# Layer norm in three hops, clearing behind a semaphore, shorter root guess and stacking, priorities by stage

## The chip, the cores and the metric

The kernel runs on the 8 cores of one Trainium2 chip, the same program on each. Every core computes 2 of the 16 sequences and talks to no other core. The metric is the device time of the slowest core in microseconds. A core has five engines that run side by side: TensorE (PE, here also "the array"), VectorE (DVE), ScalarE (ACT), GpSimd (POOL) and SyncE (SP), which issues the transfers. Each takes its instructions strictly in its own order, and a wait on a semaphore holds back all that stands behind it on that engine.

## What is computed

A macaron layer: half a feed-forward layer, attention, half a feed-forward layer, each with a layer norm and a residual. The reference, condensed (all in float32):

```python
def layer(x):                              # x: 16 sequences x 256 tokens x 128
    x = x + 0.5 * ffn(layernorm(x))
    x = x + attention(layernorm(x))
    return x + 0.5 * ffn(layernorm(x))
def layernorm(x): return (x - mean(x)) / sqrt(var(x) + 1e-5)
def ffn(x):                                # 8 experts of 128 -> 256 -> 128, best 2 of each token, and a shared one
    scores = softmax(x @ gate_w); w, idx = top_k(scores, 2); w = w / (sum(w) + 1e-20)
    y = sum_e w_per_expert[:, e] * ((silu(x @ w_gate[e]) * (x @ w_up[e])) @ w_down[e])
    return y + (silu(x @ ws_gate) * (x @ ws_up)) @ ws_down
def attention(x):                          # 16 query heads, 4 key heads, head size 8, causal
    q, k = rotary(rms_norm(x @ Wq.T)) * q_gain, rotary(rms_norm(x @ Wk.T))
    v = (x @ Wv.T) * sigmoid(x @ Wg.T)
    a1, a2 = causal(q[:4], k[:4], v[:4]), causal(q[4:], k[4:], v[4:])      # halves of each head
    return concat(a1 - lp * a2, a1 + lp * a2) @ Wo.T
```

## The kernel before

Activations stand transposed (features on the 128 partitions, a sequence's 256 tokens in the free dimension). There are six stages: feed-forward run 0 and run 1 (sequence 0 and 1, first layer), attention 0 and 1, feed-forward run 2 and 3. An expert of a run is numbered c (0 to 35, nine for a run, the shared one first, in the last run last).

A product in float32 is made of three fast ones: every operand is split into a rounded high part and a remainder (w_hi, w_lo; x_hi, x_lo), and L1188 to L1190 issue hi*hi, lo*hi and hi*lo. ScalarE writes w_hi as each expert's weights land (split_hi, L700), VectorE w_lo (split_lo, L847). All nine experts stay in SBUF for the four runs.

An expert costs the array gate_proj and up_proj (6 matmuls of 256 columns each) and down_proj (L1257). Between them ScalarE takes silu from the gate_proj bank, VectorE multiplies with up_proj's bank (hidden, L989) and then with the token's weight of this expert (weigh_v, L998). There is one bank each for gate_proj and up_proj, so gate_proj(c) waits for silu(c-1) and up_proj(c) for hidden(c-1).

The norm l (0 and 1 for runs 0 and 1, 2 and 3 for the attentions, 4 and 5 for runs 2 and 3) has these steps: stats and moments on VectorE (L864, L871), lifted (two instructions: minus the mean, variance plus epsilon; L878, L879), power on GpSimd (rstd to the power -0.5, L642, then mean times rstd, L643), normed on ScalarE (two activations, L717), turn_x on the array (L1196), x_hi on ScalarE, x_lo on VectorE. The gate follows: logits, then a chain of small VectorE steps that ends in weights_lo, turn_w, keep_w and spread, which lay each token's weight over all partitions with the help of the tile pick.

Attention b: project, keep_qkv (qkv and squares), rotate on GpSimd, a root by a bit guess (three steps) and three Newton rounds on VectorE, scale_heads, and stacking of queries and keys into qs and ks (stack_hi and stack, L1060 to L1073). They are turned (turn_k, turn_q) and placed by ScalarE (place_k into kb, L769, place_q). 24 scores follow (L1317, with a mask L1316 for two of three), each reduced by VectorE (score_max, L1092). The maxima are stacked as further rows (shift_hi, shift), turned again (turn_q2), and 24 mixes (L1328, L1331) give the shifted scores, transposed; ScalarE exponentiates (exp, L794), GpSimd clears above the diagonal (causal), values (L1343, L1347) multiplies, keep_o, turn_o, denominators and normalise finish a quarter.

The order on each engine is not written out: plan() simulates the steps with costs in microseconds (PARTS) and earliest times (CLEARED, LOADED). At each point an engine takes, of the steps that are ready within PATIENCE, the one with the longest way to the end plus a lead: AHEAD of the stage plus PREFER of the step's name. Five work banks are dealt out in the same pass. The transfers on SyncE are in a fixed order: sequence 0, the small inputs, two experts, sequence 1, seven experts, the attention weights.

## Time and profile before

| | us |
|---|---|
| median of 3 runs | 180.85 |
| lowest and highest | 180.69, 181.17 |
| profiled execution | 180.73 |
| its span on the slowest core (core 1) | 179.0 |
| spans of the other cores | 176.8 to 178.7 |
| busy: PE, DVE, ACT, POOL | 164.5, 135.8, 94.3, 53.3 |

The time is that of the slowest core; the span is counted from a core's first to its last instruction. Of the views, the cores come first, then busy time by stretches, then the time lines of single engines. A busy array is not an array at its peak: a matmul that begins 0.12 us after the one before is at full pace, and one of the same size 0.21 us after it at half.

### The profile page before, as it was taken

The page shows a single profiled execution, that of the slowest core. Times are in us where ns is not written, and L with a number is a line of the kernel's source. Part 1 is how long each engine was busy: PE and PEld are TensorE (multiplying, and loading weights), DVE is VectorE, ACT ScalarE, POOL GpSimd, SP SyncE. Part 2 cuts the span into 40 slices and gives each one's busy share as a digit, 9 for nine tenths or more (in the row PEclk, how much of TensorE's full clock was granted, in tenths as well). Part 3 has the DMA queues.
Part 4 walks back from the last instruction along what each step waited for, and adds up shares of the span by engine and source line. Part 5 has one row for each costly group of instructions (what it writes and reads, how often), then busy time and mean ns, then how long its engine had stood idle before and what let it go on. Part 6 is the DMA issues. An engine that isn't in the chain of part 4 may idle for free.

```text
span 179.0 us, 3368 instructions; the slowest of 8 cores (176.8 to 179.0 us)
## 1 busy us (share of the span) xinstructions
PE 164.5 (92%) x1079; PEld 131.0 (73%) x1079; DVE 135.8 (76%) x427; ACT 94.3 (53%) x192; POOL 53.3 (30%) x123
## 2 busy tenths in 40 slices
PE   6429999999999988989998999999999999999992
PEld 5129898998999965445664577568768998999981
DVE  0464879864568996999996999866768989887870
ACT  3246456213942219578789667769845251362210
POOL 7979200000249202086450605725500100000000
PEclk9999999999999999999999999999999999999998
DMA  4996000000000000000000000000000000010001
GB/s 81 265 305 237 8 0 5 0 0 0 5 0 2 4 2 0 0 0 0 4 0 2 4 0 0 4 2 0 4 0 2 0 4 0 0 29 4 0 0 29
DMA packets 2688, 4.48 MB, mean 25 GB/s; under 512 B 368, under 2 KB 1520, under 8 KB 2672
## 3 DMA queue, kind: packets, MB, share of 16 engines
q1 hardware_dynamic: 2672, 4.27, 8.3%
q8 instruction: 9, 0.15, 0.4%
q14 instruction: 7, 0.06, 0.1%
HBM read 4.01 MB, written 0.26 MB: 24 GB/s over the span
## 4 chain that ended last, share of the span: by engine, by line
PE 50%; ACT 2%; DVE 1%; issue 1%; DVEq 0%; ACTq 0%
PE bank L1257 9%; PE bank L1188 6%; PE bank L1190 5%; PE bank L1189 5%; PE bank L1328 4%; PE bank L1317 4%; PE bank L1343 4%; PE bank L1316 3%; PE bank L1331 2%; PE bank L1357 2%; PE bank L1347 2%; PE bank L1225 1%; ACT kb L769 1%; PE bank L1292 1%; ACT q L777 1%
## 5 line engine op out<-in xcount | busy, mean ns | idle before, releaser
L1188 PE MATMUL bank<-x_hi,w_hi 128*128 128x256 f32 x144 | 47.9, 332 | 0.4 <-ACT act_g L746 0.4
L1189 PE MATMUL bank<-x_hi,w_lo 128*128 128x256 f32 x144 | 41.0, 285 | 0.0
L1190 PE MATMUL bank<-x_lo,w_hi 128*128 128x256 f32 x144 | 41.0, 284 | 0.0
L1257 PE MATMUL bank<-hid,w_raw 128*128 128x256 f32 x144 | 36.7, 380 | 0.2 <-DVE hid L998 0.2
L1092 DVE TENSOR_REDUCE mx<-bank 128x4 f32<-128x512 f32 x48 | 31.0, 683 | 4.3 <-PE bank L1317 4.0
L989 DVE TENSOR_TENSOR hid<-act_g,bank 128x512 f32<-128x512 f32 x36 | 24.6, 683 | 11.1 <-PE bank L1190 8.8
L684 POOL TENSOR_SCALAR_AFFINE_SELECT probs<-probs 128x256 f32<-128x256 f32 (+1 forms) x48 | 22.9, 486 | 26.4 <-ACT probs L794 25.2
L1188 PEld LDWEIGHTS bank<-x_hi,w_hi 128*128 128x128 f32 x144 | 28.0, 194 | 3.6 <-issue 1.3
L1189 PEld LDWEIGHTS bank<-x_hi,w_lo 128*128 128x128 f32 x144 | 28.1, 195 | 0.7
L1190 PEld LDWEIGHTS bank<-x_lo,w_hi 128*128 128x128 f32 x144 | 27.9, 194 | 0.0
L794 ACT ACTIVATE probs<-bank 128x512 f32<-128x512 f32 x48 | 26.4, 604 | 1.9 <-PE bank L1331 1.0
L1257 PEld LDWEIGHTS bank<-hid,w_raw 128*128 128x128 f32 x144 | 24.7, 189 | 3.1 <-DVE hid L998 0.6
L1317 PE MATMUL bank<-kb,q 128*128 128x512 f32 x48 | 23.4, 525 | 0.0
L998 DVE TENSOR_TENSOR hid<-hid,w_all 128x512 f32<-128x512 f32 x32 | 21.9, 686 | 0.6
L744 ACT ACTIVATE act_g<-bank 128x512 f32<-128x512 f32 x18 | 10.8, 602 | 19.0 <-PE bank L1190 18.9
L746 ACT ACTIVATE act_g<-bank 128x512 f32<-128x512 f32 x18 | 10.8, 597 | 18.5 <-PE bank L1190 13.2
L642 POOL TENSOR_TENSOR rstd<-rstd,minus_half 128x2 f32<-128x2 f32 x6 | 4.2, 701 | 50.1 <-DVE rstd L879 50.1
L980 DVE SCALAR_TENSOR_TENSOR act_g<-act_g,bank 128x512 f32<-128x512 f32 x18 | 12.3, 685 | 4.6 <-ACT act_g L744 4.4
L1316 PE MATMUL bank<-mask_b,ident_b 128*128 128x512 bf16 x32 | 12.3, 385 | 1.3 <-ACT kb L769 0.5
L1328 PE MATMUL bank<-q,kb 128*128 128x512 f32 x32 | 12.4, 430 | 0.4 <-ACT q L785 0.3
L1317 PEld LDWEIGHTS bank<-kb,q 128*128 128x128 f32 x48 | 9.3, 193 | 1.3 <-issue 1.1
L735 ACT COPY w_all<-bank 128x512 f32<-128x512 f32 x16 | 8.5, 595 | 3.2 <-PE bank L1225 3.2
(153 smaller groups left out, 251.6 us busy)
## 6 DMA issues: line engine op xcount, KB each, us to landing
w_raw<-in_experts_dram SPq DMA_DIRECT2D x9, 384.0 KB, 9.4
x_sb<-in_x_dram SPq DMA_DIRECT2D x2, 128.0 KB, 4.1
out_dram<-x_sb SPq DMA_DIRECT2D x2, 128.0 KB, 1.9
wa_raw<-in_att_w_dram SPq DMA_DIRECT2D x1, 176.0 KB, 10.1
small<-in_small_dram SPq DMA_DIRECT2D x1, 28.0 KB, 3.1
```

The lines of the kernel that those rows point to most:

```text
L684: g.affine_select(out=v, in_=v, compare_op=ALU.is_ge, fill=0.0, base=0, pattern=pat, channel_multiplier=-1).then_inc(causal_done, 1)
L794: read_bank(s.activation(probs[:, hp % 2, j, :], ps_of("mix", b, u)[:], ACT.Exp, scale=float(HALF) ** -0.5), "mix", b, u)
L989: v.tensor_tensor(hid[:, c % 3, :], act_g[:, c % 2, :], u_ps[:], ALU.mult).then_inc(hid_done, 1)
L998: v.tensor_tensor(hv, hv, wv, ALU.mult).then_inc(weighed_dve, 1)
L1092: read_bank(v.tensor_reduce(mx[:, b, c, half, rep, :], ps_of("scores", b, u)[:].rearrange("p (r k) -> p r k", r=KVH), AX.X, ALU.max), "sco ...
L1188: t_.matmul(o, a_hi, m_hi, start=start, stop=False)
L1189: t_.matmul(o, a_lo, m_hi, start=False, stop=False)
L1190: return t_.matmul(o, a_hi, m_lo, start=False, stop=stop)
L1257: ins = t_.matmul(y_ps[:, 0:SEQ], w_raw[:, e, 2, k], hid[:, c % 3, m], start=n == 0 and h == 0, stop=n == NE - 1 and h == 1)
L1316: t_.matmul(o, ident_b[:], mask_b[:], start=True, stop=False)
L1317: t_.matmul(o, q1[:, half, rep, qt * P:(qt + 1) * P], kb[:, b, half, :, kt * P:(kt + 1) * P], start=not diagonal, stop=True).then_inc(unit ...
L1328: ins = t_.matmul(o[:], kb[:, b, half, j, 0:P], q2[:, half, i0:i0 + 2, :], start=True, stop=True)
```

## The change

- Norm: lifted is gone. power takes the variance as it is, adds epsilon on GpSimd and raises to -0.5; normed is two VectorE instructions (minus mean, times rstd). The path is VectorE, GpSimd, VectorE.
- The six clearing steps wait on xn_done for both first tiles, and the plan puts them behind normed(1). pick is made in a step of its own, make_pick, from 0.8 us.
- The root guess multiplies the bits by -0.5 and adds the constant in one instruction, instead of a shift and a subtraction.
- Stacking a half takes 4 and 3 instructions instead of 8 and 4: both token halves of the keys, and both copies of the queries, go in one.
- PREFER has a number for each stage; many costs in PARTS, the leads, the earliest times and the warm-up (13 and 2 matmuls instead of 10 and 5) are changed. So the order differs nearly everywhere. normalise(1, .) has a further wait, for combine(0), which its place in the order already gave.

```diff
-WEIGH_BY_VECTOR = tuple(c for c in range(NE * RUNS) if ORDERS[c // NE][c % NE] != E)
+WEIGH_BY_VECTOR = (1, 2, 3, 4, 5, 6, 7, 8, 10, 11, 12, ...
-WARM_UP = (10, 5)
-PATIENCE = 0.09
+WARM_UP = (13, 2)
+WARM_MATMUL = 0.215
+PATIENCE = 0.1
-AHEAD = (-308.7, -464.8, -40.9, -35.1, -24.5, -43.8)
+AHEAD = (123.1, -155, 2.9, 8.1, -2.5, 958.3)
-    "add_att": 4.8, "add_y": 5.5, "all_odds": -1.7, ...
+    "add_att": (0, 0, 4.7, -10.3, 0, 0), "add_y": (-4.9, -4.8, 0, 0, -2.3, -28.3), ...
...
-        engine_of[key], start_from[key], ahead[key] = engine, at, AHEAD[stage] + PREFER.get(name, 0)
+        engine_of[key], start_from[key], ahead[key] = engine, at, AHEAD[stage] + PREFER.get(name, NO_LEAD)[stage]
...
-        step(V, "lifted", l, after=[("moments", l)])
-        step(G, "power", l, after=[("lifted", l), ("make_ident",)])
-        step(S, "normed", l, after=[("power", l), ("turn_x", l - 2) if l >= 2 else None])
+        step(G, "power", l, after=[("moments", l), ("make_ident",)])
+        step(V, "normed", l, after=[("power", l), ("turn_x", l - 2) if l >= 2 else None])
...
             def clear_q(b):
+                pool.wait_ge(xn_done, BATCH)
                 g.memset(qs[:, b].bitcast(F32), 0.0).then_inc(q_cleared, 1)
...
             def clear_v(b):
+                pool.wait_ge(xn_done, BATCH)
...
             def clear_k(b):
+                pool.wait_ge(xn_done, BATCH)
...
             def power(l):
-                self_.done(g.tensor_tensor(rstd[:, p], rstd[:, p], minus_half[:], ALU.pow))
-                g.tensor_tensor(less_mean[:, p], less_mean[:, p], rstd[:, p], ALU.mult).then_inc(rstd_done, 1)
+                self_.done(g.tensor_scalar(rstd[:, p], mv[:, p, :, 1], LN_EPS, None, ALU.add))
+                g.tensor_tensor(rstd[:, p], rstd[:, p], minus_half[:], ALU.pow).then_inc(rstd_done, 1)
...
-            def lifted(l):
-                v.tensor_scalar(less_mean[:, p], mv[:, p, :, 0], -1.0, None, ALU.mult)
-                v.tensor_scalar(rstd[:, p], mv[:, p, :, 1], LN_EPS, None, ALU.add).then_inc(stats_done, 1)
+            def normed(l):
+                dve.wait_ge(rstd_done, l + 1)
+                if l >= 2:
+                    dve.wait_ge(xT_done, l - 1)
+                for j in range(SUB):
+                    ins = v.tensor_scalar(xn[:, p, j, :], x_sb[:, b, j, :], mv[:, p, j, 0:1], rstd[:, p, j:j + 1],
+                                          ALU.subtract, ALU.mult)
+                ins.then_inc(xn_done, 1)
...
-                elif k == 1:
-                    ins = v.tensor_scalar(bits(mt), bits(mt), 1, None, ALU.logical_shift_right)
                 else:
-                    ins = v.tensor_scalar(bits(mr), bits(mt), -1, RSQRT_MAGIC, ALU.mult, ALU.add)
+                    ins = v.tensor_scalar(bits(mr), bits(mt), -0.5, RSQRT_MAGIC, ALU.mult, ALU.add)
...
-                for j in range(SUB):
-                    rq_, rk_ = stacked_from(half, j)
-                    qs_, ks_ = qs[:, b, j, half], ks[:, j, half]
-                    v.tensor_copy(ks_[:, :, 0:4], rk_)
-                    v.tensor_copy(ks_[:, :, 8:12], rk_)
-                    v.tensor_copy(qs_[:, :, :, 0:4], rq_)
-                    ins = v.tensor_copy(qs_[:, :, :, 4:8], rq_)
+                rk_ = keys_of(half)
+                for c in (0, 8):
+                    v.tensor_copy(ks[:, :, half, :, c:c + 4], rk_)
+                for j in range(SUB):
+                    rq_ = queries_of(half, j).rearrange("p (i o) r d -> p i r o d", o=1)
+                    ins = v.tensor_copy(qs[:, b, j, half, :, :, 0:8].rearrange("p i r (o d) -> p i r o d", o=2),
+                                        rq_.broadcast_to((P, REP, KVH, 2, HALF)))
```

What it moves is seen at three places. First GpSimd at the start of the program: qs, ks and v are cleared tiles, pick the selection tile, before and rank_bar the rank tiles, L642 the power. Before:

```order
L597 MEMSET qs 128x2048
L603 MEMSET ks 128x512
L604 MEMSET ks 128x16x2
L605 MEMSET v 128x512
L606 MEMSET v 128x16
L576 MEMSET before 128x64
L578 MEMSET rank_bar 128x2 x8
L579 MEMSET pick 16x1024
L580 AFFINE_SELECT before<-before 128x64
L583 AFFINE_SELECT pick<-pick 16x1024
L584 AFFINE_SELECT pick<-pick 16x1024
L642 TENSOR_TENSOR rstd<-rstd,minus_half 128x2
```

And after, where L606 to L609 make pick, L669 and L670 are the power of the first two norms, and L629 begins the clearing:

```order
L606 MEMSET pick 16x1024
L608 AFFINE_SELECT pick<-pick 16x1024
L609 AFFINE_SELECT pick<-pick 16x1024
L599 MEMSET rank_bar 128x2 x8
L600 MEMSET before 128x64
L601 AFFINE_SELECT before<-before 128x64
L669 TENSOR_SCALAR rstd<-mv 128x2
L670 TENSOR_TENSOR rstd<-rstd,minus_half 128x2
L669 TENSOR_SCALAR rstd<-mv 128x2
L670 TENSOR_TENSOR rstd<-rstd,minus_half 128x2
L629 MEMSET ks 128x512
```

The clearing has moved from ahead of the first power to behind the second one, and the selection tile ahead of the rank tiles.

Second VectorE at the start. Before (L864, L871: statistics and moments; L847: w_lo; L883: x_lo):

```order
L864 BN_STATS st<-x_sb 128x6 x2
L871 BN_AGGR mv<-st 128x2 x2
L878 TENSOR_SCALAR less_mean<-mv 128x2
L879 TENSOR_SCALAR rstd<-mv 128x2
L847 TENSOR_TENSOR w_lo<-w_raw,w_hi 128x512
L864 BN_STATS st<-x_sb 128x6 x2
L871 BN_AGGR mv<-st 128x2 x2
L847 TENSOR_TENSOR w_lo<-w_raw,w_hi 128x512
L878 TENSOR_SCALAR less_mean<-mv 128x2
L879 TENSOR_SCALAR rstd<-mv 128x2
L847 TENSOR_TENSOR w_lo<-w_raw,w_hi 128x512 x2
```

After (L881, L888: statistics and moments; L898: normed; L864: w_lo; L904: x_lo):

```order
L881 BN_STATS st<-x_sb 128x6 x2
L868 TENSOR_TENSOR gw_lo<-small,gw_hi 128x8
L888 BN_AGGR mv<-st 128x2 x2
L898 TENSOR_SCALAR xn<-x_sb,mv,rstd 128x128 x2
L881 BN_STATS st<-x_sb 128x6 x2
L864 TENSOR_TENSOR w_lo<-w_raw,w_hi 128x512
L904 TENSOR_TENSOR x_lo<-bank,x_hi 128x256
L888 BN_AGGR mv<-st 128x2 x2
L864 TENSOR_TENSOR w_lo<-w_raw,w_hi 128x512
```

The statistics of the second sequence now stand ahead of the first w_lo and of x_lo, and the two normalising instructions ahead of them.

Third ScalarE at the end of attention 0 (L794: exp, L802: keep_o, L785: place_q2, L769: place_k, L777: place_q). Before:

```order
L785 CAST q<-bank 128x512
L794 ACTIVATE probs<-bank 128x512 x6
L802 COPY o_sb<-bank 128x512
L794 ACTIVATE probs<-bank 128x512 x2
L769 CAST kb<-bank 32x256 x4
L777 CAST q<-bank 128x512 x2
L785 CAST q<-bank 128x512
L802 COPY o_sb<-bank 128x512
L769 CAST kb<-bank 32x256 x4
L794 ACTIVATE probs<-bank 128x512 x6
```

After (L810: exp, L818: keep_o, L801: place_q2, L785: place_k, L793: place_q):

```order
L810 ACTIVATE probs<-bank 128x512 x7
L818 COPY o_sb<-bank 128x512 x2
L801 CAST q<-bank 128x512 x2
L810 ACTIVATE probs<-bank 128x512 x12
L818 COPY o_sb<-bank 128x512
L793 CAST q<-bank 128x512
L785 CAST kb<-bank 32x256 x4
L793 CAST q<-bank 128x512
L818 COPY o_sb<-bank 128x512
L793 CAST q<-bank 128x512
L785 CAST kb<-bank 32x256 x4
```

Before, the keys of attention 1 were placed with six exponentials of attention 0 still to come; now all twelve of its second half stand ahead of them, in one row.

## Rows read from the trace of the kernel before

**Rows 1.** The view of the cores: span and granted clock of each.

```profile
core 1: 179.0 us, clock 0.997
...
core 5: 177.0 us, clock 0.981
```

**Rows 2.** The view by stretches, core 1: busy us (instructions) of each engine, clock, DMA.

```profile
60.00:70.00 10.00, 8.75 (x58) 6.84 (x56) 8.11 (x47) 3.99 (x10) 0.90 (x2) 1.00 0.01 2
...
75.00:80.00 5.00, 4.01 (x17) 1.78 (x15) 5.00 (x18) 4.10 (x8) 3.53 (x9) 1.00 0.00 0
```

**Rows 3.** The time line, core 1, all engines, from 0 to 16 us: start, duration, what.

```profile
1.53 1.80 POOL L597 MEMSET qs<- 128x2048 f32 x1
...
4.67 0.48 DVE L864 BATCH_NORM_STATS2 st<-x_sb 128x6 f32<-128x128 f32 x2
...
4.87 0.94 POOL L579 MEMSET pick<- 16x1024 f32 x1
...
7.36 1.35 POOL L584 TENSOR_SCALAR_AFFINE_SELECT pick<-pick 16x1024 fp32r<-16x1024 f32 x1
...
8.68 0.69 POOL L642 TENSOR_TENSOR rstd<-rstd,minus_half 128x2 f32<-128x2 f32 x1
...
9.09 0.49 DVE L864 BATCH_NORM_STATS2 st<-x_sb 128x6 f32<-128x128 f32 x2 [1.33 <-DMA x_sb<-in_x_dram]
...
10.92 0.62 ACT L700 CAST w_hi<-w_raw 128x512 fp32r<-128x512 f32 x1 [2.65 <-DMA w_raw<-in_experts_dram]
...
11.44 0.88 ACT L717 ACTIVATE xn<-x_sb,less_mean,rstd 128x128 f32<-128x128 f32 x2
...
12.37 0.69 PE L1196 MATMUL bank<-ident_r,xn 128*128 128x128 f32 x2 [6.11 <-ACT xn L717]
```

**Rows 4.** The time line of the array, core 1, from 0 to 60 us.

```profile
1.63 4.63 PE L1184 MATMUL bank<-ident_r 128*128 128x512 f32 x10 [1.63 <-POOL ident_r L571]
...
14.99 0.41 PE L1188 MATMUL bank<-x_hi,w_hi 128*128 128x256 f32 x1
15.21 0.41 PE L1189 MATMUL bank<-x_hi,w_lo 128*128 128x256 f32 x1
...
21.52 0.28 PE L1188 MATMUL bank<-x_hi,w_hi 128*128 128x256 f32 x1
21.64 0.28 PE L1189 MATMUL bank<-x_hi,w_lo 128*128 128x256 f32 x1
...
36.29 1.02 PE L1257 MATMUL bank<-hid,w_raw 128*128 128x256 f32 x4
```

**Rows 5.** The time lines of core 0 (first two rows) and core 2, 4 to 13.

```profile
7.60 1.42 DVE L847 TENSOR_TENSOR w_lo<-w_raw,w_hi 128x512 fp32r<-128x512 f32 x1 [1.37 <-ACT w_hi L700]
...
8.45 1.13 POOL L642 TENSOR_TENSOR rstd<-rstd,minus_half 128x2 f32<-128x2 f32 x1
...
9.84 0.49 DVE L864 BATCH_NORM_STATS2 st<-x_sb 128x6 f32<-128x128 f32 x2 [1.82 <-DMA x_sb<-in_x_dram]
```

**Rows 6.** The time lines of VectorE and the array, core 1, from 58 to 128 us.

```profile
58.61 0.68 DVE L989 TENSOR_TENSOR hid<-act_g,bank 128x512 f32<-128x512 f32 x1
...
69.82 3.68 DVE L1092 TENSOR_REDUCE mx<-bank 128x4 f32<-128x512 f32 x6 [1.51 <-PE bank L1317]
...
88.12 2.01 DVE L1092 TENSOR_REDUCE mx<-bank 128x4 f32<-128x512 f32 x3
...
95.54 0.39 PE L1316 MATMUL bank<-mask_b,ident_b 128*128 128x512 bf16 x1
...
115.09 2.82 DVE L1092 TENSOR_REDUCE mx<-bank 128x4 f32<-128x512 f32 x4 [0.67 <-PE bank L1317]
...
127.47 0.51 PE L1331 MATMUL bank<-q,kb 128*128 128x256 f32 x2
```

**Rows 7.** The page's costliest groups: form and count, busy, mean ns, idle before.

```profile
L1092 DVE TENSOR_REDUCE mx<-bank 128x4 f32<-128x512 f32 x48 | 31.0, 683 | 4.3 <-PE bank L1317 4.0
...
L794 ACT ACTIVATE probs<-bank 128x512 f32<-128x512 f32 x48 | 26.4, 604 | 1.9 <-PE bank L1331 1.0
```

More of the change, by code:

```diff
@@ L59 @@
 SPLIT_BY_GPSIMD = ()
[L60 removed]
+WEIGH_BY_VECTOR = (1, 2, 3, 4, 5, 6, 7, 8, 10, 11, 12, 13, 14, 15, 16, 17, 19, 20, 21, 22, 23, 24, 25, 26, 27, 28, 29, 30, 31, 32, 33, 34)
 WORK_BANKS = 5
[L62 to L82 removed]
@@ L118 @@
 TABLE_LOAD = 1.3
-CLEARED = {"q": (0.6, 20.0), "v": (0.6, 60.0), "k": (20.0, 30.0), "mask": 50.0}
-LOADED = {"x": 5.2, "small": 4.5, "expert": 6.4, "next": 1.75, "att": 21.5}
+CLEARED = {"q": (9.0, 20.0), "v": (9.0, 60.0), "k": (20.0, 30.0), "mask": 40.0}
+LOADED = {"x": 5.0, "small": 4.7, "expert": 6.95, "next": 1.5, "att": 21.5}
 def plan():
@@ L154, in plan @@
     step(G, "make_lambda", at=60.0)
-    for b in range(BATCH):
-        for part in "qvk":
-            step(G, "clear_" + part, b, at=CLEARED[part][b])
     step(S, "load_table", after=[("make_ident",)])
@@ L223, in attention @@
         step(V, "mean_sq", b, after=[("keep_qkv", b)])
-        for k in range(3):
+        for k in range(2):
             step(V, "guess", b, k, after=[("guess", b, k - 1) if k else ("mean_sq", b), last("scale_heads", b - 1)])
         for k in range(3 * NEWTON):
-            step(V, "newton", b, k, after=[("newton", b, k - 1) if k else ("guess", b, 2), ("make_gain",)])
+            step(V, "newton", b, k, after=[("newton", b, k - 1) if k else ("guess", b, 1), ("make_gain",)])
         step(G, "rotate", b, after=[("keep_qkv", b), ("make_rotary",), last("scale_heads", b - 1)])
@@ L269, in plan @@
         stage = f
-        norm(f, [], at=LOADED["x"] + 3 * f)
+        norm(f, [], at=LOADED["x"] + 2.7 * f)
         gate(f, f)
         ffn(f, f)
+    for b in range(BATCH):
+        for part in "qvk":
+            step(G, "clear_" + part, b, after=[("normed", BATCH - 1)], at=CLEARED[part][b])
     for b in range(BATCH):
@@ L1160, in _ @@
             does = {"split_lo": split_lo, "split_gate_lo": split_gate_lo, "split_att_lo": split_att_lo,
-                    "stats": stats, "moments": moments, "lifted": lifted, "x_lo": x_low,
+                    "stats": stats, "moments": moments, "normed": normed, "x_lo": x_low,
                     "gate_max": gate_max, "less_max": less_max, "compare": compare, "lower": lower, "count": count,
```

112 lines of the change are left out of this document (65 added, 47 removed), and 13 rows, old and new, of the table PARTS.

## The prediction

> **What bounds the kernel now.** I read the cores first, then the array's busy share by stretches, then the time lines of the stretches where the array (TensorE) waits or is slow. All cores run the same program; core 1 is the slowest with 179.0 us, core 5 needs 177.0 [rows 1]. In the long middle the array issues back to back, so what counts is how early its useful work begins and where it has holes.
>
> The beginning is the big hole. GpSimd clears qs, ks and v and builds the selection tile from 1.53 to 8.71; the power of the first norm (L642) stands behind that and starts at 8.68, though the statistics of the tokens were begun at 4.67. Then ScalarE owes the normalised tile, but in its queue the third expert's split stands ahead, which waits 2.65 us for its weights, until 10.92. The tile is written from 11.44, and the array turns it at 12.37 after 6.11 us of idleness [rows 3]. Useful products start at 14.99, and they start slowly: matmuls of 256 columns begin 0.22 us apart (14.99, 15.21), which is the 1.2 GHz level; at 21.52 and 21.64 they are 0.12 apart, the 2.4 GHz level [rows 4]. (The granted clock column shows 1.00 in both, so I go by these starts.) From 14.99 to 20.11 about 5.1 us pass at half pace, worth 2.6 us.
>
> The second hole is the passage from the second expert run to attention 0. VectorE's last work there is the root iteration and the stacking, late and in a row, and then score maxima of 0.68 us each bound the scores: its first one is at 69.82, after 1.51 us of waiting for the array [rows 6], and between 75 and 80 it is busy 5.00 of 5.00 us [rows 2]. From about 81 us on the array is the bound again.
>
> **The change part by part.**
>
> *The first norm.* GpSimd now runs ident, the selection tile, the rank tiles, power. From the free GpSimd at 1.53: memset 0.94 and two selects of 1.1 and 1.35 give 5.1, nine small memsets and a select give 5.9 [rows 3], the small ones being read from the same stretch. Power is now an addition and the power itself: 0.2 to 0.4 plus 0.69, so 7.0. VectorE normalises in two instructions; the trace has none of this form, the nearest are its statistics (0.48 for two of the same size) and the ScalarE pair (0.88 for two); I take 0.5, being on VectorE. The array turns at 7.6 instead of 12.37, x_hi follows at 8.7. ScalarE no longer owes the tile, so its wait for the third expert (10.92) is off this path.
>
> But a new wait takes its place: in VectorE's new row the statistics of the second sequence stand ahead of w_lo(0) and x_lo(0). They wait for a transfer that landed at 9.09 here and at 9.84 on core 2 [rows 3, 5]. Queued behind them: w_lo(0) 0.69, x_lo(0) 0.42, and so the array's first products. 9.09 + 0.48 + 0.69 + 0.42 gives 10.7. So useful work starts at 10.7, not at 9, and 4.3 us earlier than 14.99.
>
> *The next 17 us.* Now VectorE is the bound. w_lo(1) follows the second moments at once, and GpSimd runs the second power in the same microsecond. On core 0 such a meeting is in the trace: w_lo took 1.42 instead of 0.69 while the power took 1.13 [rows 5]. So w_lo(1) ends at 12.2, the gate's chain at 14.2, hidden(0) at 14.8. From there to the end of hidden(5) VectorE has five hiddens, seven w_lo and four weighings at 0.61 apart (9.8 us), x_lo, wa_lo, two normalising instructions (1.2) and thirteen small ones of the gate (1.9): 12.9 us, so 27.7; following each wait by hand gives 28.1. The array was then on down_proj(3); up_proj(6), gate_proj(7) and down_proj(4) (0.7, 0.7, 0.9) follow, so at 30.9 it has finished 15 gate_proj and up_proj together and 5 down_proj. Before, it had finished 16 and 4, which is the same amount within 0.2 us, at 36.29 [rows 4]. **Term one: 5.4 us less.** Its ends: 4.3 if only the start moves and the pace is no better, 6.8 (4.3 + 2.6) if VectorE hides everything.
>
> The pace in this term is taken as full. Thirteen warm-up matmuls at 0.43 (ten took 4.63 [rows 4]) last until 7.2, the hole until the turn is 0.4 us, then two more, then a hole of 1.6 before 10.7; the array fell to half pace before only after holes of 6 us. Where VectorE is the bound, half pace would cost less than double anyway.
>
> *The clearing behind the semaphore.* It waits for the second normalised tile, about 14.8. Behind it on GpSimd stand only the gain, the rotary tables and, some 25 us later, the third power. It is needed by the stacking in the fifties: hidden, cost nothing. If that cover were gone, 6 us of memsets would show.
>
> *Root guess and stacking.* One instruction of three hops goes (0.2 to 0.4 us of VectorE, twice). Stacking has 7 instructions a half instead of 12; the elements are the same, so of 2.3 us for a sequence I save 0.2. VectorE gains 0.4 a norm by normalising and loses the two lifting instructions (0.17). All told VectorE's total is the same within 0.5 us; the other norms lie beside array work. Zero.
>
> *Attention.* Here I use before's clock, with term one taken off. The stacking stands between hidden(15) and hidden(16); hidden(15) was at 58.61 [rows 6]. That makes the first score maximum 64.5 instead of 69.82, and the last of attention 0 82.7 instead of 90.13 (88.12 and 2.01). Then the new order gives it back: mix(0,12) to mix(0,23) come in one row, behind the values, and the twelve exponentials (0.49 apart, [rows 7]) bound them, from 86.6 to 92.5. ScalarE places the keys of attention 1 only after them, 2.6 us more, so scores(1,0) is at 95.1; before 95.54. VectorE is idle for about 4 us there. From 95.3 it has 24 maxima at 0.61, 2.4 of shifts and 3.2 of other work, so the last maximum ends at 115.7; before at 117.91. But values(1,0), two turns and eleven mixes are still open then. Going on in array work, the point "all mixes done" comes at 125.4; before, at 127.81 [rows 6], it had 1.75 us more done (up_proj(19) and values(1,2), less a turn), so the like point is 126.06. **Term two: 0.6 us less**, with ends of 2.5 less (VectorE's idle time removed, nothing given back) and 1.5 more (if each alternation costs half a microsecond more).
>
> *The last two runs* are array-bound in both (a cycle of 2.36 us an expert), the tail is the same: zero.
>
> **The slowest core.** It need not be core 1 any more. The transfer that sets the start differs by 0.75 us between cores 1 and 2, and some core may be at half pace for a while. I add 0.6.
>
> **Sum.** The profiled execution took 180.73 us, its span on core 1 was 179.0, 1.7 lie around it; the median of the runs is 180.85, so no correction. 180.73 - 5.4 - 0.6 + 0.6 = 175.3 us.
>
> **Rivals.**
> 1. *Attention gives the start back.* All mixes in one row bound by ScalarE, then scores bound by VectorE with no mixes left to fill the array: if each costs 1.5 us more than worked out, the result is 178.3; between 177 and 180.3. For it: VectorE had work for 9.7 of 10 us in most of this stretch before, so its idle 4 us are really lost. Chance 0.17.
> 2. *More than the sum.* The passage at 65 to 81 was worth 4.5 us of array holes before; if the exponentials run ahead and VectorE hides the start, 2.5 + 6.0 are gained: 172.2, between 171 and 173.5. Chance 0.14.
> 3. *Slower: the array stays at half pace.* Place: 7 to 30 us, where in the new order it has holes of 0.3 to 0.7 us at every hidden. Price: one microsecond for each microsecond of work at half pace. It decides once 6 us of array work beyond 10.7 are at half pace; if all 15 up to the mark were, and VectorE's waits covered 6 of them, the sum would be 175.3 + 9 = 184. Against it: on core 1 the pace rose at 20 to 21 us although the work was broken by 0.35 us holes. Chance 0.07.
> 4. *The change doesn't do what it says*: the first tile is still late, because the rank tiles or the selection take longer than above. It would show as a turn after 10 us and leave 178.5 to 180.5. Little speaks for it. Chance 0.04.
>
> **How the numbers follow.** The forecast's case (173.5 to 177) has 0.58. The range 173.0 to 178.5 leaves out most of rival 2, the slow half of rival 1 and rivals 3 and 4, together about 0.2. A measurement here tells 0.3%, about 0.5 us, from no change. Faster: 0.58 + 0.14 + 0.17 + part of 4 = 0.90. Within 0.3%: 0.03. Slower: 0.07.
>
> **What would show it.** On the changed profile: the turn of the first tile at 7.5 to 8; VectorE waiting for x_sb until 9.1; first 256-column products at 11 to 11.5, 0.12 us apart; hidden(5) ending near 28; first score maximum near 59 (64.5 - 5.4) with the last experts' down_proj still to come; a ScalarE-bound row of twelve exponentials with VectorE idle; the end of the span near 173.5. It is wrong if products of the first run stay 0.21 apart past 15 us, if a second wait for weights shows in the first 20 us, or if scores of attention 1 start later than 91.

## The result, and the profile after

The changed kernel takes 184.04 us (median of four runs, 183.69 to 186.65), beside 181.0 for the kernel before on the same chip. The ratio is 1.0153, 95% interval 1.0124 to 1.0182: slower by 1.5%. The ratio leaves out the executions in which the cores of one die took longer than those of the other at a lower clock, among them the one of 186.65. Forecast were 175.3 us and a range of 173.0 to 178.5.

The profiled execution took 184.02 us. The view of the cores, span and mean granted clock of each (before: [rows 1]):

```profile
core 0: 179.9 us, clock 0.972
core 1: 174.9 us, clock 0.990
...
core 4: 182.3 us, clock 0.961
core 5: 176.7 us, clock 0.981
core 6: 174.0 us, clock 0.990
core 7: 182.3 us, clock 0.963
```

Before, the cores lay within 2.2 us (176.8 to 179.0). Now they need between 174.0 and 182.3 for the same program, and the slowest sets the time. Which cores are slow changes from one execution to the next, but each of the executions had one near 182. So the reader needs two cores side by side: core 6, the best, and core 4, one of the worst. The page is that of core 4; its lines on the span, the clock in 40 slices of 4.6 us, the chain that ended last, and VectorE's product of the hidden layer:

```profile
span 182.3 us, 3340 instructions; the slowest of 8 cores (174.0 to 182.3 us)
...
PEclk9966995799999999999999999999999999999999
...
PE 79%; DVE 10%; DMA 5%; issue 2%; ACT 2%; POOL 1%; DVEq 0%
...
L1010 DVE TENSOR_TENSOR hid<-act_g,bank 128x512 f32<-128x512 f32 x36 | 28.2, 783 | 10.5 <-PE bank L1210 7.9
```

The clock is low in slices 3 and 4 and again in 7 and 8, and L1010 has a mean of 783 ns though its median is 687. Both lead to the first 36 us. The time line of the array there, core 4:

```profile
7.65 0.72 PE L1204 MATMUL bank<-ident_r 128*128 128x512 f32 x2
...
11.46 0.35 PE L1208 MATMUL bank<-gw_hi,x_hi 128*128 128x8 f32 x1 [3.09 <-DVE x_lo L904]
11.67 0.35 PE L1209 MATMUL bank<-gw_hi,x_lo 128*128 128x8 f32 x1
...
27.07 0.29 PE L1235 MATMUL bank<-ident_r,w_parts 128*16 128x128 f32 x2 [3.53 <-DVE w_parts L994]
28.04 1.99 PE L1245 MATMUL bank<-wt,pick 16*128 16x256 f32 x8
```

The same on core 6:

```profile
10.18 0.24 PE L1208 MATMUL bank<-gw_hi,x_hi 128*128 128x8 f32 x1 [1.97 <-DVE x_lo L904]
10.29 0.25 PE L1209 MATMUL bank<-gw_hi,x_lo 128*128 128x8 f32 x1
...
10.92 0.56 PE L1208 MATMUL bank<-x_hi,w_hi 128*128 128x256 f32 x1
...
21.31 0.29 PE L1235 MATMUL bank<-ident_r,w_parts 128*16 128x128 f32 x2 [0.25 <-DVE w_parts L994]
22.29 1.20 PE L1245 MATMUL bank<-wt,pick 16*128 16x256 f32 x8
```

The first 256-column product, at 14.99 before [rows 4], is at 10.92 here. Core 4 has two holes: 3.09 us ahead of the first logits and 3.53 us ahead of the turn of the token weights, where core 6 has 1.97 and 0.25. Behind the second, the eight spreading products take 1.99 us instead of 1.20. The granted clock says why. Core 4 by stretches (busy us of PE, PEld, DVE, ACT, POOL with instructions, then the clock, DMA share, GB/s):

```profile
12.00:16.00 4.00, 4.00 (x20) 4.00 (x20) 2.04 (x11) 1.32 (x3) 0.84 (x2) 0.50 0.97 271
...
18.00:28.00 10.00, 6.47 (x51) 6.04 (x50) 9.44 (x16) 4.19 (x10) 8.53 (x13) 1.00 0.03 12
...
30.00:34.00 4.00, 4.00 (x14) 3.46 (x14) 2.42 (x5) 1.92 (x5) 0.00 (x0) 0.50 0.01 2
```

It is at 0.50 (1.2 GHz) from 11.5 to 17.9, at 1.00 (2.4 GHz) until the second hole, and at 0.50 again from 28 to 35. Core 6 also fell, at 10.9, but only until 14.1, and never again.

What made the second hole? VectorE on core 4:

```profile
9.90 0.49 DVE L881 BATCH_NORM_STATS2 st<-x_sb 128x6 f32<-128x128 f32 x2 [2.65 <-DMA x_sb<-in_x_dram]
...
10.90 0.42 DVE L904 TENSOR_TENSOR x_lo<-bank,x_hi 128x256 fp32r<-128x256 f32 x1
...
22.27 4.54 DVE L990 CAST w_parts<-w_tok 128x16 fp32r<-128x16 f32 x1
22.97 3.84 DVE L1010 TENSOR_TENSOR hid<-act_g,bank 128x512 f32<-128x512 f32 x1
26.84 0.17 DVE L994 TENSOR_TENSOR w_parts<-w_tok,w_parts 128x16 fp32r<-128x16 f32 x1
```

GpSimd on core 4:

```profile
21.48 1.81 POOL L637 MEMSET kb<- 128x2048 f32 x1
23.23 1.81 POOL L623 MEMSET qs<- 128x2048 f32 x1
24.97 1.81 POOL L637 MEMSET kb<- 128x2048 f32 x1
```

And VectorE on core 6, whose three fills ran from 20.10 to 25.4:

```profile
9.62 0.42 DVE L904 TENSOR_TENSOR x_lo<-bank,x_hi 128x256 fp32r<-128x256 f32 x1
...
19.84 0.16 DVE L990 CAST w_parts<-w_tok 128x16 fp32r<-128x16 f32 x1
```

A copy of 16 numbers per partition takes 0.16 us on core 6, where it starts 0.26 us ahead of the fills, and 4.54 on core 4, where it starts inside them and ends with the last (26.81 against 26.78). On cores 2 and 3 it also started ahead of the fills, and took 0.17 us. On cores 1, 5, 0 and 7 it started inside them and took 1.50, 2.41, 4.21 and 4.97 us: it got in at a joint between two fills (1 and 5) or at the end of the row (0 and 7). The hidden product queued behind it has no trouble of its own, it only stands in the queue.

Not every VectorE instruction with one operand is held up so. The reciprocal of the gate, on core 6, starts and ends inside a fill at its usual length:

```profile
16.62 1.81 POOL L623 MEMSET qs<- 128x2048 f32 x1
```

```profile
17.93 0.16 DVE L979 RECIPROCAL rtop<-top 128x2 f32<-128x2 f32 x1
```

So it does on cores 1, 2 and 3, and on cores 0, 4 and 5 a reduction of 128x16 (L970) takes 0.16 to 0.17 us inside the same fill.

From the first attention on, both cores do the same work at the same pace. The first score maximum on core 6 and on core 4 (before: 69.82, [rows 6]):

```profile
61.71 3.68 DVE L1110 TENSOR_REDUCE mx<-bank 128x4 f32<-128x512 f32 x6 [0.66 <-PE bank L1337]
```

```profile
69.96 3.68 DVE L1110 TENSOR_REDUCE mx<-bank 128x4 f32<-128x512 f32 x6 [0.66 <-PE bank L1337]
```

They are 8.25 us apart there and 8.3 at the end. Of this 5.76 had arisen by the turn of the weights (27.07 less 21.31): 3.28 is the longer wait for w_parts, the other 2.5 a start that was 1.3 later and more time at half pace. The last 2.5 came behind it, at half pace again.

In the stretches of [rows 2], in which core 6 is some 8 us further on in its work than core 1 was, its array is busier, 9.44 and 5.00 us in place of 8.75 and 4.01:

```profile
60.00:70.00 10.00, 9.44 (x52) 6.30 (x50) 9.28 (x25) 6.28 (x13) 1.12 (x3) 1.00 0.00 1
...
75.00:80.00 5.00, 5.00 (x35) 2.84 (x34) 4.76 (x9) 2.96 (x6) 4.92 (x11) 1.00 0.01 3
```

### The profile page after: what moved, and what is told of

It is laid out like the page before. It is cut to its first block, busy times and chain, and to the rows that moved or that the text cites. A ratio compares the mean times of both kernels' runs of the same rounds, so it can differ in the third digit from the quotient of the medians.

```text
span 182.3 us, 3340 instructions; the slowest of 8 cores (174.0 to 182.3 us)
## 1 busy us (share of the span) xinstructions
PE 168.7 (93%) x1079; PEld 134.8 (74%) x1079; DVE 137.5 (75%) x405; ACT 88.7 (49%) x180; POOL 51.8 (28%) x123
## 3 DMA queue, kind: packets, MB, share of 16 engines
HBM read 4.01 MB, written 0.26 MB: 23 GB/s over the span
## 4 chain that ended last, share of the span: by engine, by line
PE 79%; DVE 10%; DMA 5%; issue 2%; ACT 2%; POOL 1%; DVEq 0%
PE bank L1277 18%; PE bank L1208 12%; PE bank L1209 10%; PE bank L1210 10%; PE bank L1337 5%; DMA x_sb<-in_x_dram 5%; PE bank L1348 5%; PE bank L1336 4%; PE bank L1363 3%; PE bank L1245 3%; DVE w_parts L990 3%; PE bank L1312 3%; PE bank L1351 2%; DVE mx L1110 2%; PE bank L1377 2%
## 5 line engine op out<-in xcount | busy, mean ns | idle before, releaser
L1209 PE MATMUL bank<-x_hi,w_lo 128*128 128x256 f32 x144 | 41.8, 290 | 0.0
L1210 PE MATMUL bank<-x_lo,w_hi 128*128 128x256 f32 x144 | 41.8, 290 | 0.0
L1010 DVE TENSOR_TENSOR hid<-act_g,bank 128x512 f32<-128x512 f32 x36 | 28.2, 783 | 10.5 <-PE bank L1210 7.9
L1110 DVE TENSOR_REDUCE mx<-bank 128x4 f32<-128x512 f32 x48 | 30.1, 681 | 2.2 <-PE bank L1337 2.2
L1210 PEld LDWEIGHTS bank<-x_lo,w_hi 128*128 128x128 f32 x144 | 28.6, 198 | 0.0
L1277 PEld LDWEIGHTS bank<-hid,w_raw 128*128 128x128 f32 x144 | 26.0, 195 | 3.0 <-DVE hid L1019 0.3
L810 ACT ACTIVATE probs<-bank 128x512 f32<-128x512 f32 x48 | 25.5, 624 | 3.1 <-PE bank L1348 1.9
L1337 PE MATMUL bank<-kb,q 128*128 128x512 f32 x48 | 22.5, 526 | 0.0
L762 ACT ACTIVATE act_g<-bank 128x512 f32<-128x512 f32 x18 | 10.7, 597 | 21.2 <-PE bank L1210 13.9
L669 POOL TENSOR_SCALAR rstd<-mv 128x2 f32<-128x2 f32 x6 | 1.7, 280 | 57.0 <-DVE mv L888 57.0
L1348 PE MATMUL bank<-q,kb 128*128 128x512 f32 x32 | 11.7, 430 | 0.6 <-DVE an L1148 0.3
```

The lines of the kernel that those rows point to most:

```text
L810: read_bank(s.activation(probs[:, hp % 2, j, :], ps_of("mix", b, u)[:], ACT.Exp, scale=float(HALF) ** -0.5), "mix", b, u)
L1010: v.tensor_tensor(hid[:, c % 3, :], act_g[:, c % 2, :], u_ps[:], ALU.mult).then_inc(hid_done, 1)
L1110: read_bank(v.tensor_reduce(mx[:, b, c, half, rep, :], ps_of("scores", b, u)[:].rearrange("p (r k) -> p r k", r=KVH), AX.X, ALU.max), "sco ...
L1209: t_.matmul(o, a_lo, m_hi, start=False, stop=False)
L1210: return t_.matmul(o, a_hi, m_lo, start=False, stop=stop)
L1277: ins = t_.matmul(y_ps[:, 0:SEQ], w_raw[:, e, 2, k], hid[:, c % 3, m], start=n == 0 and h == 0, stop=n == NE - 1 and h == 1)
```

## The experiments

Theory A: two things, a copy that is locked out by a row of fills, and an early hole that costs the array its pace. Its rivals: B, the long copy is only a symptom of something else, such as the slow array; C, the pace falls for another reason than the hole. To undo one thing at a time, the order of all engines was kept as in the kernel after, except where a diff says otherwise.

### Is it the lock?

```
-    v.tensor_copy(w_parts[:, :, 0:E], w_tok[:])
+    v.tensor_tensor(w_parts[:, :, 0:E], w_tok[:], w_tok[:], ALU.max)
```

> The kernel after, with one VectorE instruction in another form: the copy of w_tok into the first half of w_parts (L990, a copy that took 4.54 us on core 4 and 0.16 on core 6) is a maximum of w_tok with itself, which reads two operands; order, waits and values stay. Theory A (a copy with one operand can't run while GpSimd's fills do, and waits for a gap between them or for their end; the two-operand form can): L990 takes under 0.3 us on every core though it starts inside the fills (21.5 to 26.8 on core 4), the array's hole of 3.5 us ahead of turn_w(0) shrinks to under 1 on every core, no core falls to half pace a second time at 28, and every core ends like core 5 (176.7, with a lock of 2.4) or better: slowest span near 175.5, time 177 to 178. Theory B (the array's pace alone does it, and the long copy is only a symptom, such as a wait for a semaphore that the record counts as busy time): L990 stays at 2 to 5 us on the late cores, time 183 to 185. The half pace from about 11 to 17 us stays under both.

Measured: 178.05 us (177.58 to 178.26), ratio to before 0.9824 (0.9768 to 0.9879). Spans 174.3 to 176.3. On core 5 of this run the fills began at 20.92, and the copy in its new form lay inside them:

```profile
22.04 0.17 DVE L990 TENSOR_TENSOR w_parts<-w_tok 128x16 fp32r<-128x16 f32 x1
```

The hole ahead of turn_w(0) was 0.26 us there and the clock stayed at 1.00 from 18 to 34 us. On all eight cores the instruction took 0.16 or 0.17 us, and on seven of them it started inside a fill. This is theory A, with the slowest core 0.8 us over what it gave (176.3, expected 175.5); B is out. The form of one instruction of 16 elements per partition was worth 6.0 us.

The same from the other side: leave the copy, move the fills.

```
 def clear_k(b):
     pool.wait_ge(xn_done, BATCH)
+    pool.wait_ge(wtok_done, 1)
     g.memset(kb[:, b].bitcast(F32), 0.0).then_inc(k_cleared, 1)
```

> The kernel after, with one more wait ahead of each clearing of kb: it waits for the first w_parts (L994) too, so that the three large fills that stand in a row on GpSimd (kb, qs, kb, 5.3 us) begin only behind it. Theory A: the copy at L990 never meets a fill, takes 0.17 us on all cores, the fills then run from 21 to 27 beside two-operand work, and the time is that of the run with the two-operand form, 177 to 178. If the time stays at 183 to 185 while the copy is short, the half pace from 11 to 17 us is the whole cause. If it is over 179 with a short copy, the fills hurt something else where they now lie.

Measured: 177.76 us (177.58 to 178.31), ratio 0.9817 (0.977 to 0.9863). The copy took 0.17 us on all eight cores, and GpSimd waited for it, here on core 4:

```profile
23.28 1.81 POOL L638 MEMSET kb<- 128x2048 f32 x1 [2.36 <-DVE w_parts L995]
```

Two ways to keep copy and fills apart give the same time within 0.3 us. The lock of the copy by the fills is shown.

### Is it the hole that costs the pace?

```
-    for _ in range(WARM_UP[k]):
+    for _ in range((13, 12)[k]):
```

> The kernel after, with 12 warm-up products of 512 columns behind the first turn of x in place of 2 (at 0.22 us each at full pace they end near 10.1 instead of 8.2); the order of all other work stays. The hole ahead of the first logits goes from 2.0 to 3.2 us to 0 to 1.3. Theory A (the hole loses the pace): the granted clock stays 1.00 from 7.5 us on, the products of the first run stand 0.11 to 0.12 us apart from the start, the copy at L990 comes at 19 to 20 us, ahead of GpSimd's run of fills, and is never locked out; no core is over 173.5, time 174 to 175.5. Theory C (the pace falls for another reason, such as the small products of 8 columns or the weights' transfers in full flow at that time): the pace still falls to half at about 11 us, late cores meet the fills, time 183 to 185.

Measured in three of its executions: 175.9 to 176.34 us, ratio 0.9721 (0.9668 to 0.9774), mean clock 0.996 to 1.000 on all cores. A fourth, the profiled one, took 540 us, so its trace doesn't show the kernel's own time. The middle one, 176.15, is 0.65 us over the upper end of theory A and nowhere near theory C. Since this edit also takes the copy out of the fills, it was repeated with the two-operand copy:

> The kernel after with the two-operand copy and 12 warm-up products behind the first turn: the array works through the time in which it would otherwise wait for x_lo(0), and nothing else is moved, so it differs from the run with the two-operand copy by the hole alone. Theory A (the idle stretch costs the pace, not the transfers in flow nor the small products): the granted clock of 8 to 18 us is 1.00 on all cores, where it was 0.50 for 3 to 6 us in the kernel after; spans 172.5 to 174.5, time 175.5 to 176.5, 1.5 to 2.5 less than 178.05. Theory C (something else takes the pace): clock 0.50 from about 11 us again, 178 or more.

Measured: 175.6 us (175.51 to 175.66), ratio 0.9703 (0.9684 to 0.9721), spans 173.1 to 173.9, closer together than in any other version. On core 3, where x_lo(0) still came late:

```profile
7.50 3.02 PE L1204 MATMUL bank<-ident_r 128*128 128x512 f32 x12
11.06 0.24 PE L1208 MATMUL bank<-gw_hi,x_hi 128*128 128x8 f32 x1 [0.54 <-DVE x_lo L904]
```

```profile
12.00:18.00 6.00, 5.92 (x44) 5.44 (x43) 5.86 (x24) 3.98 (x9) 3.35 (x6) 1.00 0.77 263
```

The clock is 1.00 from 12 to 18 with the weights' transfers in full flow (263 GB/s) and the products of 8 columns still there. Theory C is out: idleness of the array cost the pace, and that was worth 178.05 - 175.6 = 2.45 us (2.2 by the two ratios to the kernel before, as each run was set beside its own measurement of it).

### Which wait makes the hole?

```
     PLAN, BANK = plan()
+    steps = PLAN["vector"]
+    steps.remove(("stats", (1,)))
+    steps.insert(steps.index(("x_lo", (0,))) + 1, ("stats", (1,)))
```

> The kernel after, with one step moved on VectorE: the statistics of sequence 1, which wait for its transfer (landed at 8.8 to 9.9 us by core), stand behind x_lo(0) instead of ahead of w_lo(0) and x_lo(0). Theory A: x_lo(0) is done near 9.1 on every core and no longer waits for the transfer; the array's hole shrinks from 2.0 to 3.2 us to about 1.0 and is the same on all cores; the full pace of 7.5 us holds, products stand 0.11 apart from 9.2 on, no copy is locked out; slowest span 172 to 173.5, time 173.5 to 175.5. Theory C (pace falls whatever the hole): half pace from about 10 to 14 us as on core 6, spans 173.5 to 175 as on that core, time 175.5 to 177 when no core meets the fills, 183 to 185 when one does.

Measured: 174.79 in one execution, with all cores between 172.1 and 173.1, and 179.85, 180.83 and 181.36 in the others, each with one or two cores at 178 to 180. In the profiled one the first logits start at 8.76 on core 5 behind a hole of 0.55 us. Core 4 started as early and kept the full pace up to the copy, yet:

```profile
19.74 4.21 DVE L993 CAST w_parts<-w_tok 128x16 fp32r<-128x16 f32 x1
```

```profile
24.21 0.28 PE L1238 MATMUL bank<-ident_r,w_parts 128*16 128x128 f32 x2 [3.20 <-DVE w_parts L997]
```

So the second cause is left: the lock met a core that had started early. An early start doesn't protect the copy, since the fills move forward with it. My expectation that nothing would be locked out was wrong: on cores 6 and 7 too the copy took 1.07 and 1.24 us.

The first cause is cured on six cores, not on all. Cores 0, 3, 4, 5 and 6 had a hole of 0.55 us and core 1 one of 0.82, and kept the full pace. Core 7, whose x_lo(0) came later, fell behind a hole of 1.43 us, and core 2 behind this one:

```profile
9.22 0.24 PE L1211 MATMUL bank<-gw_hi,x_hi 128*128 128x8 f32 x1 [0.76 <-DVE x_lo L907]
```

Its clock was 0.50 from 11 to 13 us. A hole of 0.76 us was followed by half pace and one of 0.82 was not, so the length of that hole alone doesn't tell on which core the pace falls.

Both edits together:

> The kernel after with both single edits: the two-operand form of the copy into w_parts, and the statistics of sequence 1 behind x_lo(0). Theory A (the two causes are the early hole with its loss of pace, and the lock of the copy behind the fills, and nothing else): the run with the move alone had one execution in which no core was over 173.1 us, 174.8 us in all, and others near 180 with one or two cores locked out; with the lock gone every execution gives 174 to 175.5, ratio to before 0.96 to 0.97, and no core over 174.5. Theory D (cores that wait for something else as well): some cores still at 176 or more, time 177 to 180.

Measured: 176.12 us (175.06 to 176.79), ratio 0.9722 (0.969 to 0.9754). Most cores need 172 to 173.5, and none is near 178 any more, but in four of six executions one core was at 174.2 to 175.1. The time is 0.6 us over the expectation's upper end, and theory D had part of the truth. In the profiled execution the slow core was core 2 (174.2), at a clock of 1.00 throughout the first 60 us. Two of ScalarE's splits there waited long for their weights:

```profile
11.25 0.62 ACT L730 CAST w_hi<-w_raw 128x512 fp32r<-128x512 f32 x1 [2.23 <-DMA w_raw<-in_experts_dram]
...
15.94 0.62 ACT L730 CAST w_hi<-w_raw 128x512 fp32r<-128x512 f32 x1 [1.69 <-DMA w_raw<-in_experts_dram]
```

silu stood behind them in ScalarE's row, and the array waited for it for 1.42 and 0.93 us. No edit took this wait away; what each such wait costs was not measured. Core 0, as an example of a good one, reached its first score maximum here:

```profile
60.18 3.68 DVE L1113 TENSOR_REDUCE mx<-bank 128x4 f32<-128x512 f32 x6 [0.66 <-PE bank L1340]
```

With three warm-up products more:

```
+    for _ in range((13, 5)[k]):
```

> The run with both edits, and 5 in place of 2 warm-up products behind the first turn, which end near 8.9 us, where x_lo(0) is done on most cores. If the holes of 0.6 to 1.4 us that are left ahead of the first logits still cost pace on a late core (core 7 fell to half at 11.2 us behind a hole of 1.43 in the run with the move alone), the late cores gain 0.5 to 1 us and the slowest sets the time: 173.5 to 175, 0 to 1 us better than with both edits alone. If the warm-ups now stand in the way of the logits, 0.2 to 0.5 us worse.

Measured: 175.44 us (175.1 to 176.62), ratio 0.9701 (0.9675 to 0.9728). It is 0.7 us under both edits alone, and the intervals of the two ratios overlap, so the gain isn't shown. This and the run with 12 warm-ups and the two-operand copy are the best versions, 3.0% faster than the kernel before and some 4.5% faster than the kernel after.

### What the held-back clearing is worth

```
 def clear_q(b):
-    pool.wait_ge(xn_done, BATCH)
...
+    steps = PLAN["gpsimd"]
+    for part in "vq":
+        steps.remove(("clear_" + part, (0,)))
+        steps.insert(1, ("clear_" + part, (0,)))
```

> The run with both edits, with the clearing's waits taken out again and that of qs(0), ks and v(0) put first on GpSimd, where the kernel before has it; kb(0), qs(1) and kb(1) stay where they are. GpSimd's queue holds 3.0 us of fills ahead of the norm's power, so power(0) comes at about 8.6 instead of 5.6, the turn near 10.3 instead of 7.3 and the first logits near 11.8. Theory A (the held-back clearing is what lets the norm be early): 3 us later and, behind a hole of some 3 us between the 13 warm-ups and the turn, half pace for 2 to 5 us, which costs 1 to 2.5 more: 178 to 180.5. Rival (the transfers of x and the weights bound the start anyway): within 1 us of the run with both edits.

Measured: 183.11 us (182.19 to 183.68), ratio 1.0128 (1.0095 to 1.0161): 7.0 us slower than both edits, more than theory A had (178 to 180.5 us). The part that it named is there: the turn came at 10.31 behind a hole of 2.78 us (core 3), and the clock was at 0.50 until 17. I put the rest down to a second lock. Without the wait, the fills of kb start before the norm of sequence 1, whose two instructions read one operand each:

```profile
16.82 3.82 DVE L902 TENSOR_SCALAR xn<-x_sb,mv,rstd 128x128 f32<-128x128 f32 x2
...
20.64 0.68 DVE L868 TENSOR_TENSOR w_lo<-w_raw,w_hi 128x512 fp32r<-128x512 f32 x1
```

```profile
21.37 0.58 PE L1212 MATMUL bank<-x_hi,w_hi 128*128 128x256 f32 x1 [2.28 <-DVE w_lo L868]
```

The pair takes 0.60 us where no fill runs; on the other cores it took 2.02 to 3.82. So held back, the clearing spares the norms, but its fills then meet a later one-operand instruction, the copy. The edit did two things, it took the waits out and put the first fills ahead of the norm; what each costs alone was not measured.

### Guess, stacking, norm, priorities

The guess in two instructions and the stacking in twelve for each half, as before:

```
+    v.tensor_scalar(bits(mt), bits(mt), 1, None, ALU.logical_shift_right)
+    v.tensor_scalar(bits(mr), bits(mt), -1, RSQRT_MAGIC, ALU.mult, ALU.add)
...
+    for j in range(SUB):
+        v.tensor_copy(ks_[:, :, 0:4], rk_)
+        v.tensor_copy(ks_[:, :, 8:12], rk_)
+        v.tensor_copy(qs_[:, :, :, 0:4], rq_)
+        v.tensor_copy(qs_[:, :, :, 4:8], rq_)
```

> The run with both edits, with the root's guess in two instructions again and the stacking in 12 instructions for each half in place of 7, in the same places. Theory A, as the prediction had it (this work lies beside the array's): within 0.4 us of the run with both edits. Rival: the stacking stands on the way from the keys' scaling to the first scores in the first attention, where two halves with 5 instructions of 0.1 to 0.2 us more each give 1.0 to 2.0 us, and the first score maximum is later by that: 1 to 2 us slower.

Measured: 177.34 us (176.51 to 178.35), 1.2 us over both edits. The median core went from 172.8 to 173.8. On core 4 the stacking of sequence 0 runs from 54.36 to 56.76, 2.4 us; in the run with both edits, on core 0, from 54.55 to 56.26, 1.7. Core 4 of the run with both edits had its first score maximum at 59.92, and with the old stacking at 60.59, 0.7 us later, so for sequence 0 the whole difference is on the path. The rest of the 1.2 us was not followed to sequence 1. This is the rival, at its low end.

The norm in four hops, ScalarE normalising, placed right ahead of x_hi on ScalarE:

```
+    for l in range(3 * BATCH):
+        steps.remove(("normed", (l,)))
+        steps.insert(steps.index(("moments", (l,))) + 1, ("lifted", (l,)))
+        PLAN["scalar"].insert(PLAN["scalar"].index(("x_hi", (l,))), ("normed", (l,)))
```

> The run with both edits, with the norm in its old four hops again: VectorE negates the mean and adds the epsilon, GpSimd raises to the power and multiplies the mean, ScalarE normalises; the clearing stays held back and all else stays in place. Theory A (the held-back clearing gave the early start, the three hops a part of it): power(0) as early as before the edit, then one more GpSimd multiply (0.2 to 0.6 us) and ScalarE's hop in place of VectorE's, so the turn of x at 7.9 to 8.3 instead of 7.3, 0.6 to 1.0 us later, and the same later on: 176 to 177.5, 0.5 to 1.5 us slower than both edits. Rival (the norm's form is the main gain, or ScalarE's queue holds the norms of the later runs up): 2 us slower or more.

Measured: 184.03 us (182.35 to 194.17), ratio 1.0123 (1.0083 to 1.0163), 7.9 over both edits (7.3 by the ratios). Theory A had 0.5 to 1.5, so it missed, and the rival's 2 us or more holds. The first turn was at 8.21 on core 0 in place of 7.32, the 0.9 that was expected (7.6 to 8.9 on the eight cores); but the array waited there at every one of the six norms (the view of waits: whom, for what, us in total, times, longest):

```profile
PE bank L1231 <- ACT xn L752: 8.1, 6, 1.6
```

I take that for my placing more than for the norm's form: ahead of x_hi ScalarE begins the tile only when the array is about to need it. No run separates the two, so what three hops are worth is left open.

The kernel after, with the two-operand copy and the old table of priorities:

```
-AHEAD, PREFER = (the table by stage)
+AHEAD, PREFER = (the table of the kernel before, each number for all six stages)
```

> The kernel after with the two-operand copy, and with the table of priorities of the kernel before (one number for a step in all stages) in place of the one by stage; three-hop norm, held-back clearing, guess and stacking stay, and the planner orders everything anew. In that order the statistics of sequence 1 already stand behind x_lo(0), the norm of sequence 1 comes much later on VectorE, and the fills behind it. Theory A (the gain is the early start, and the priorities by stage moved the wait that made the hole): no hole over 1.5 us at the start, time 175 to 178, no worse than the two-operand copy with the new table (178.05). Rival (the new table carries the gain, the rest of the order gets worse with the old one): 179 us or more.

Measured: 208.58 us, ratio 1.1514 (1.1476 to 1.1553). No hole over 1.2 us at the start of core 2, as expected, but in the middle the array stands still, from 90 to 100 us for 5.3 of 10, and the largest group of its waits is again the norm's:

```profile
PE bank L1276 <- DVE xn L958: 6.9, 3, 3.4
```

Theory A was wrong on the time, and the rival's bound of 179 is met at a size that it didn't foresee. A table of priorities belongs to the steps it was made for; this run says nothing on whether numbers by stage are better than one number a step.

## Why the prediction was wrong

Step by step, with the sum's own terms:

- *First norm, 7.6 to 10.7.* Right in its mechanism. The turn came at 7.33, the wait for the transfer of sequence 1 stood where I put it, and the first products were held by it (x_lo(0) began between 9.62 on core 6 and 10.90 on core 4). I had taken the spread of that transfer as 0.75 us; it was 1.3.
- *The pace is taken as full.* **Wrong**, and it had decided between the forecast and rival 3. I had set the hole at 1.6 us and leaned on a trace that showed a loss of pace only behind 6 us of idleness. The holes were 1.97 to 3.24, and every core fell to 0.50. With x_lo first, holes of 0.55 and 0.82 us ahead of the logits didn't cost the pace, and those of 0.76 and 1.43 did; a little later in the run with both edits holes of 1.42 to 1.58 (cores 2, 5, 7) didn't; and behind the 3.20 us at the copy, with x_lo first, the clock fell again (0.77 from 24 to 28 on core 4). Measured price: 2.45 us. The trace of the kernel before had shown what follows a hole of 0.35 us and one of 6.11 and nothing between, and I set 1.6 with the shorter one without a reason; and the same hole is longer on the cores whose transfer is later.
- *w_lo(1) until 12.2, held up by the second power.* **Missed.** It took 0.66 us on all eight cores and ended at 10.77 on core 6; it was GpSimd's addition, begun beside it, that took 0.56 us instead of 0.23. The 0.7 us that I had charged for this were not paid, yet hidden(0) ended at 14.6, near the 14.8 forecast, since the array at half pace now held it up.
- *Term one.* On core 6 hidden(5) ended at 28.4 (forecast 27.7 to 28.1) and the fifth down_proj at 31.4 (forecast 30.9): 4.9 us gained in place of 5.4, even with 3 us at half pace. Two misses of opposite sign, the pace and w_lo(1), helped to keep this near the forecast.
- *The clearing behind the semaphore: hidden, cost nothing.* **Wrong, and the costliest step**: 6.0 us, which is 184.04 less 178.05. I had weighed the fills against w_lo, an instruction of two operands, which takes 0.69 us in the middle of the fills on core 6 of the changed kernel too, and carried that over to all of VectorE. The trace of before had the counterexample, on core 2, which I had not read (on cores 3 and 5 the same instruction took 0.90 and 1.10 us). VectorE and GpSimd there:

```profile
18.31 1.21 DVE L928 TENSOR_SCALAR th<-th 128x16 f32<-128x16 f32 x1
```

```profile
17.69 1.80 POOL L610 MEMSET kb<- 128x2048 f32 x1
```

  An instruction of one operand, usually 0.17 us, ended with the fill at 19.5. The Trainium skill (SBUF — State Buffer, Who interferes with whom) says that copies, casts and operations with a scalar can enter a mode of VectorE that uses the port shared with GpSimd, and that whoever is second is blocked for the whole of the other's instruction. The lock of the copy agrees, and so does its absence in the two-operand form; but the block lasted 4.54 and 4.97 us where a fill takes 1.81, so it went on through several fills in a row, and here the measurement decides. In the prediction I had cited the half of that rule which speaks of two operands.
- *Root guess and stacking: zero.* Mis-sized. I had counted elements (0.2 us for a sequence); 5 instructions fewer a half, with the guess, gave 1.2 us in the time, of which 0.7 are seen on the path of sequence 0.
- *Attention, 0.6 us less.* On core 6 the first score maximum was at 61.7 (59 forecast) and both the end of the row of twelve exponentials and scores(1,0) were 2.5 us later than forecast; but the second attention made that up, and "all mixes done" was at 119.9, where 120.0 follows from 125.4 less term one. The tail then took 1.2 us more than the like stretch before. Sum for core 6: 179.0 - 174.0 = 5.0 us gained, 6.0 forecast. This sets the best core beside the slowest one of the kernel before, and so flatters the forecast: the best core before took 176.8, so best to best it is 2.8 us, and core 1 itself went from 179.0 to 174.9.
- *The slowest core, +0.6.* **Wrong**, and the form in which the two other misses reached the time. The slowest core was 8.3 us above the best. I had treated the eight cores as one kernel with a little noise; but a hole whose length depends on a transfer, and a copy that either meets a fill or not, are two draws per core, and the metric takes the worst of eight.

Rival 3 named the half pace and gave 184 us. That its number came out is luck, as its mechanism did so only in part: not 15 us of work at half pace, but on core 4 some 6 us, again 7, and 3.3 us of a lock that it didn't name. The lock made up the larger part, 6.0 of the 8.4 us that the two causes together were worth (184.04 less 175.6). That the kernel with both causes taken away needs 175.6 us, beside the 175.3 forecast, is partly luck too, given the misses above. The chance of 0.07 for rival 3 was too small: its point of decision was argued from one core and one transition.

## What to carry to other kernels

Ask of every fill that moves on GpSimd which copies, casts and operations with a scalar on VectorE now lie beside it, above all small ones that the array waits for; give those a two-operand form, or let the fills wait for them. When a change makes the array's start earlier, count what it leaves idle behind the warm-up, and fill it with products that need no data, as long as they don't delay the first useful one, since a hole that is short on one core is longer on the core whose data came last. Where the metric is the slowest of eight cores, price each event that a core may or may not meet at its full size, not at its mean.

## What the runs showed of the hardware

- A VectorE copy of 128x16 elements beside back-to-back GpSimd fills of 1.81 us took 4.97 us in the worst case, 0.17 away from them; the same operation as a maximum of two operands took 0.17 us in the middle of the fills. Sometimes the copy got in at the first or second joint (1.50, 2.41 us), sometimes only at the end of the row. What decides that, no run here tells. A reciprocal of 128x2 and a reduction of 128x16 beside such a fill kept their 0.15 to 0.18 us.
- The norm's pair of 128x128 operations with scalars took 0.60 us alone and up to 3.82 beside the same fills.
- Products of 512 columns in the idle stretch kept the clock at 1.00 on all eight cores in the first 60 us (12 warm-ups, 3.02 us). With 12 of them the median core needed 173.8 us, with 2 and the earlier x_lo 172.8; but the slowest core was never over 173.9 with 12, and between 173.3 and 175.1 with 2 and the earlier x_lo, so the medians of the two versions are 0.5 us apart in favour of the one that idles less. Why its median core is 1 us longer was not tested.
